# Self attentions of a two-layer decoder: banks for scores by key, order of values and transposed maxima, and fewer filler matmuls

## The diff under test

Units of scores by key get another table of banks: units 0 to 7 use 4 and 5 in turn as before, and units 8 to 15 use 1, 4, 5, 1, 2, 3, 4, 5. A unit waits for the last exponential that used its bank, or for the reduction that frees it. On ScalarE both copies of a pair's maxima come before the first exponential, and the copy for the third quarter moves from VectorE to ScalarE, after six exponentials. On TensorE the second pair's transposes come before the first unit, `values(0, 1)` and the third quarter's transposes before unit 6, and the first `by_query` before `values(2, ...)`, after a wait for the twelfth exponential. Fillers are left out or shortened in s1 and x1, at seven places.

```diff
-            return kc, pair, SELF_S[n % 2] if n < LATE_S else (2, 3, *SELF_S)[(n - LATE_S) % 4]
+            return kc, pair, BY_KEY[n]
...
-        LATE_S = 10
+        BY_KEY = (4, 5) * 4 + (1, 4, 5, 1, 2, 3, 4, 5)
...
# ScalarE
                 pair_with_maxima(0)
-                probabilities(0, 0, 1)
                 pair_with_maxima(1)
-                probabilities(0, 1, 3)
-                act.wait_ge(maxT_filled.sem, maxT_filled.at(L, 3))
-                act.copy(*queries_with_maxima(L, 1)).then_inc(maxT_ready.sem, 1)
-                probabilities(0, 3, 4)
-                for q in range(1, 4):
+                probabilities(0, 0, 4)
+                queries_with_their_maxima(1)
+                probabilities(1, 0, 2)
+                queries_with_their_maxima(2)
+                probabilities(1, 2, 4)
+                for q in range(2, 4):
                     probabilities(q, 0, 4)
...
# VectorE
-                        if (q, t) == (3, 0):
-                            queries_with_their_maxima(2)
...
# TensorE, cross
-                keep_busy(4, OUT[1])
                 if L == "x0":
+                    keep_busy(4, OUT[1])
                     pe.wait_ge(q0_centred, 1)
...
-                keep_busy(6, OUT[1])
                 if L == "x0":
+                    keep_busy(6, OUT[1])
                     pe.wait_ge(weights_centred, 1)
...
                 transposed_maxima(1)
-                keep_busy(4, OB[0])
+                if L == "x0":
+                    keep_busy(4, OB[0])
...
# TensorE, attention
-                keep_busy(28)
+                keep_busy(28 if L == "s0" else 20)
...
-                    if n in (LATE_S, LATE_S + 1):
-                        pe.wait_ge(max_ready.sem, max_ready.at(L, maxima_done(3, T - 1)))
-                    elif n >= 2:
-                        pe.wait_ge(p_ready.sem, p_ready.at(L, n - 1 if n < LATE_S else n - 3))
+                    if at in BY_KEY[:n]:
+                        pe.wait_ge(p_ready.sem, p_ready.at(L, max(m for m in range(n) if BY_KEY[m] == at) + 1))
+                    elif at < 4:
+                        pe.wait_ge(max_ready.sem, max_ready.at(L, maxima_done(3, at // 2)))
...
-                        pe.wait_ge(max_ready.sem, max_ready.at(L, maxima_done(3, T - 1)))
+                        pe.wait_ge(max_ready.sem, max_ready.at(L, maxima_done(3, 0)))
...
-                keep_busy(4, 2)
+                if L == "s0":
+                    keep_busy(4, 2)
...
-                keep_busy(4, SELF_Q[0])
+                if L == "s0":
+                    keep_busy(4, SELF_Q[0])
...
                 scores_by_query(0, 1, (1,))
+                scores_by_query(1, 1, (0,))
                 pe.wait_ge(v_ready.sem, v_ready.at(L, 2 * T))
                 pair_with_maxima(0)
-                scores_by_query(1, 1, (0,))
                 scores_by_query(1, 0, (1,))
-                copied(BY_KEY)
+                copied(BY_KEY_FREE)
+                pair_with_maxima(1)
...
                 scores_by_key(0, 0)
                 scores_by_query(1, 1, (1,))
-                pair_with_maxima(1)
                 scores_by_key(0, 1)
...
                 scores_by_key(1, 1)
+                values(0, 1)
+                with_maxima(2)
                 scores_by_key(1, 2)
-                with_maxima(2)
                 scores_by_query(3, 1)
                 scores_by_key(1, 3)
-                values(0, 1)
                 scores_by_key(2, 0)
...
                 for u in range(4):
                     scores_by_key(3, u)
+                pe.wait_ge(p_ready.sem, p_ready.at(L, 12))
+                for t in range(T):
+                    ins = by_query(0, t)
+                ins.then_inc(oq_filled.sem, 1)
                 values(2, 0)
                 values(2, 1)
-                for t in range(T):
-                    ins = by_query(0, t)
-                ins.then_inc(oq_filled.sem, 1)
                 values(3, 0)
...
-                    keep_busy(8, QB)
+                    keep_busy(4, QB)
```

More of the change, by code:

```diff
@@ L402, in decoder @@
         BUSY = 2
-        LATE_S = 10
+        BY_KEY = (4, 5) * 4 + (1, 4, 5, 1, 2, 3, 4, 5)
         SELF_K, SELF_Q = {"s0": (6, 4), "s1": (4, 1)}, (3, 5, 6)
-        SELF_S, SELF_M = (4, 5), 7
+        SELF_M = 7
         SELF_O, SELF_OQ, SELF_OT = (6, 0), (1, 2, 3), (7, 4)
@@ L726, in pair_with_maxima, with queries_with_their_maxima @@
                     act.copy(*queries_with_maxima(L, 0, pair)).then_inc(maxT_ready.sem, 1)
+                def queries_with_their_maxima(q):
+                    act.wait_ge(maxT_filled.sem, maxT_filled.at(L, q + 2))
+                    act.copy(*queries_with_maxima(L, q)).then_inc(maxT_ready.sem, 1)
                 pair_with_maxima(0)
-                probabilities(0, 0, 1)
                 pair_with_maxima(1)
-                probabilities(0, 1, 3)
-                act.wait_ge(maxT_filled.sem, maxT_filled.at(L, 3))
-                act.copy(*queries_with_maxima(L, 1)).then_inc(maxT_ready.sem, 1)
-                probabilities(0, 3, 4)
-                for q in range(1, 4):
+                probabilities(0, 0, 4)
[4 more added lines that the diff above has]
+                for q in range(2, 4):
                     probabilities(q, 0, 4)
@@ L1503, in by_query @@
                     return pe.transpose(bank(SELF_OQ[n])[:, at:at + 128], oT[:, u, tile * 128:tile * 128 + 128], col("ident"))
-                PAIR0, PAIR1, QUARTER1, BY_KEY, REST = {"s0": (1, 3, 4, 5, 5), "s1": (1, 4, 5, 6, 6)}[L]
+                PAIR0, PAIR1, QUARTER1, BY_KEY_FREE, REST = {"s0": (1, 3, 4, 5, 5), "s1": (1, 4, 5, 6, 6)}[L]
                 def copied(n):
                     pe.wait_ge(by_row_ready.sem, by_row_ready.at(L, n))
-                keep_busy(4, 2)
+                if L == "s0":
+                    keep_busy(4, 2)
                 pe.wait_ge(kz_ready.sem, kz_ready.at(L, 2))
@@ L1560, in attention @@
                     scores_by_key(3, u)
-                values(2, 0)
-                values(2, 1)
+                pe.wait_ge(p_ready.sem, p_ready.at(L, 12))
                 for t in range(T):
@@ L1565, in attention @@
                 ins.then_inc(oq_filled.sem, 1)
+                values(2, 0)
+                values(2, 1)
                 values(3, 0)
```

## What the kernel has to compute

```
def _L1_attn_ref(x, w_q, w_k, w_v, w_o, g):      # s1; 16 heads of 8, 4 key/value heads
    x_norm = _rms_norm(x, g)
    q = (x_norm @ w_q).reshape(b, n, N_HEADS, D_HEAD).transpose(0, 2, 1, 3)
    ...
    q = q * rf
    k = k * rf
    qkt = jnp.einsum('brkqa,bkca->brkqc', q5, k) / scale
    attn = jax.nn.softmax(qkt, axis=-1)
    s = jnp.einsum('brkqc,bkca->brkqa', attn, v)
    ...
    o = s @ w_o
    return s + o
```

## The kernel as it stood

| | before |
|---|---|
| median of 3 timed runs | 113.67 us (113.64 to 113.72) |
| profiled execution | 112.99 us, span 111.2 us on the slowest core |
| granted TensorE clock | 1.0 of full speed (0.999 on one core) |
| TensorE busy | 100.4 us, 90% of the span |
| VectorE busy | 68.6 us, 62% |
| ScalarE busy | 63.1 us, 57% |
| exponentials of the self attentions (line 721) | 32, 17.6 us in all |
| matmuls of `keep_busy` (line 1175) | 76, 20.0 us in all |

### Profiler output for the unedited kernel

One profiled execution on the slowest core, in us unless ns is written; L12 is line 12 of the kernel. 1 busy time (PEld: TensorE's weight loads), 2 busy tenths in 40 slices (PEclk: granted clock), 3 DMA queues, 4 the chain that ended last, 5 costly groups with the idle time before them and its releaser, 6 DMA issues.

```text
span 111.2 us, 2270 instructions; the slowest of 8 cores (110.8 to 111.2 us)
## 1 busy us (share of the span) xinstructions
PE 100.4 (90%) x822; PEld 61.5 (55%) x827; DVE 68.6 (62%) x215; ACT 63.1 (57%) x157; POOL 40.1 (36%) x81
## 2 busy tenths in 40 slices
PE   6997999988879999999999999798999989988991
PEld 2464855435443244568999976424445457435491
DVE  0799476646799994244395367699962645826511
ACT  4165183433477877964764864887879032284170
POOL 7598789999426800002724005000000014000600
DMA  2998999400000000000000000000000000000001
GB/s 80 140 302 261 343 336 310 147 0 6 0 3 0 0 0 0 6 0 0 0 0 0 6 0 3 0 0 0 0 6 0 0 0 0 6 0 0 0 0 47
DMA packets 2314, 5.56 MB, mean 50 GB/s; under 512 B 384, under 2 KB 1152, under 8 KB 2048
## 3 DMA queue, kind: packets, MB, share of 16 engines
q1 hardware_dynamic: 2160, 5.42, 16.5%
q10 hardware_dynamic: 144, 0.01, 0.1%
HBM read 5.30 MB, written 0.13 MB: 49 GB/s over the span
## 4 chain that ended last, share of the span: by engine, by line
PE 56%; DVE 15%; POOL 12%; ACT 8%; issue 3%; DMA 2%; another core or an unknown queue 1%; DVEq 0%; ACTq 0%; POOLq 0%
PE psum L1494 8%; PE psum L1481 7%; PE psum L1617 7%; PE psum L1605 6%; PE psum L1175 4%; PE psum L1443 3%; DMA x<-tokens 2%; DVE qs_s L1061 2%; DVE qs_s L1067 2%; POOL kz_s L484 2%; POOL rstd L458 2%; PE psum L1655 2%; PE psum L1669 2%; ACT P L649 2%; POOL vp_s L484 1%
## 5 line engine op out<-in xcount | busy, mean ns | idle before, releaser
L1175 PE MATMUL psum<-busy 128*128 128x512 bf16 (+1 forms) x76 | 20.0, 361 | 1.0 <-POOL busy L486 1.0
L458 POOL TENSOR_TENSOR rstd<-veps,minus_half 128x1 f32<-128x1 f32 x10 | 5.4, 554 | 40.8 <-DVE veps L817 30.4
L721 ACT ACTIVATE P<-psum 128x512 f32<-128x512 f32 x32 | 17.6, 602 | 3.5 <-PE psum L1481 3.2
L1067 DVE TENSOR_REDUCE qs_s<-psum 128x4 bf16<-128x1024 f32 x12 | 14.2, 1223 | 0.2 <-PE psum L1443 0.2
L1481 PE MATMUL psum<-QM_s,kz_s 128*128 128x256 bf16 (+1 forms) x64 | 11.0, 274 | 0.9 <-ACT QM_s L726 0.7
L1175 PEld LDWEIGHTS psum<-busy 128*128 128x128 bf16 x76 | 8.1, 111 | 6.5 <-issue 2.6
L1443 PE MATMUL psum<-kz_s,QA_s 128*128 128x512 bf16 x29 | 9.4, 381 | 0.8 <-ACT kz_s L668 0.3
L1494 PE MATMUL psum<-P,vp_s 128*32 128x256 f32 x128 | 9.4, 388 | 0.0
L758 ACT ACTIVATE hid<-psum,later 128x256 f32<-128x256 f32 x16 | 6.7, 472 | 4.4 <-PE psum L1605 4.4
L1481 PEld LDWEIGHTS psum<-QM_s,kz_s 128*128 128x128 bf16 (+1 forms) x64 | 4.8, 97 | 7.7 <-issue 2.0
L1617 PE MATMUL psum<-w,hid 128*128 128x128 f32 x64 | 8.3, 276 | 0.0
(11 more groups left out here) (285 smaller groups left out, 201.8 us busy)
## 6 DMA issues: line engine op xcount, KB each, us to landing
w<-expert_w SPq DMA_DIRECT2D x2, 1024.0 KB, 13.1
fw<-mlp_w SPq DMA_DIRECT2D x2, 256.0 KB, 14.4
later<-weights_later SPq DMA_DIRECT2D x1, 487.0 KB, 10.6
mid<-weights_mid SPq DMA_DIRECT2D x1, 457.0 KB, 6.7
later_rows<-bias_rows_later SPq DMA_DIRECT2D x1, 456.0 KB, 8.8
late<-weights_late SPq DMA_DIRECT2D x1, 385.5 KB, 8.1
rows<-bias_rows SPq DMA_DIRECT2D x1, 256.0 KB, 6.8
early<-weights_early SPq DMA_DIRECT2D x1, 192.0 KB, 3.7
```

Source lines behind the costliest of these rows:

```text
L458: pool.tensor_tensor(rstd[:, kind, t:t + 1], veps[:, t:t + 1], minus_half[:, 0, 0:1], ALU.pow).then_inc(rstd_ready.sem, 1)
L721: act.activation(P[:, h:h + 2, kc, :], bank(at).rearrange("p (h s) -> p h s", h=2), ACT.Exp, scale=A["scale"]).then_inc(p_ready.sem, 1)
L1067: dve.tensor_reduce(qs[L][:, h:h + QH, 0], psum[:, 2 * t:2 * t + 2, :].rearrange("p b (h c) -> p (b h) c", c=S), AX.X, ALU.max, negate=Tru ...
L1175: pe.matmul(bank(to)[:, 0:128 * wide].rearrange("p (n c) -> p n c", c=128), busy[:, :], busy[:, :].unsqueeze(1).broadcast_to([128, wide, 1 ...
```

## Forecast, written ahead of the run

It took a loop between ScalarE and TensorE over banks to bound the self attentions. Savings of 0.75 us (s1), about 0.9 (s0) and 0.3 (fillers) summed to 1.9, cut to 1.25: 112.4 us, range 111.6 to 113.2.

## On the chip

Faster: a run takes 1.4% less time than it did.

The changed kernel takes 112.09 us (111.84 to 112.25, 4 runs) where the kernel before took 113.66 us: a ratio of 0.9861, with a 95% interval of 0.9838 to 0.9883, or 1.57 us less. The profiled executions differ by 1.15 us (112.99 and 111.84), their slowest spans by 1.2 us (111.2 and 110.0). The granted clock is 1.00 on all eight cores.

A forecast was written before the change was run, and what follows sets the result against it.

The forecast's parts named there:

- A loop between ScalarE and TensorE bounds the attention, and ScalarE idles for want of a bank: Self attentions: scores by key need a bank freed by an exponential; three of six ScalarE idle times in s1 lack one.
- Ten exponentials at 0.50 us each: Self attentions, after the third copy of maxima: five banks for late units let ten exponentials follow every 0.50 us.
- The last exponential ends 0.44 us earlier in s1 and 0.72 us in s0: End of ScalarE's exponentials: about 86.0 instead of 86.44 us in s1, 46.0 instead of 46.72 in s0.
- The walk: Stepping through s1's new order: first exponential starts at 75.75 us, seventh at about 80.9, last ends at about 86.0.
- The third copy of maxima costs ScalarE 0.59 and 0.37 us: Work added to ScalarE by that copy: some 0.59 us in s1 and 0.37 us in s0.
- The slow side of the forecast: Added copies (0.96 us) and later start (1.0 us) not hidden, old gaps stay: about 114.3 us; chance of slower 0.08.
- The first exponential starts 0.5 us later: Start of ScalarE's exponentials in a self attention: waits for the second pair's maxima, some 0.5 us later.
- The transpose ahead of the values shortens the tail, by 0.31 us in s1 of the 0.75 us and by about 0.2 us in s0: TensorE after s1's last exponential: only one value block of 0.57 us follows, where 0.92 us of work did before.
- Fillers, 0.3 us: Fillers ahead of the first scores and in x1 are on the chain, about 0.2 us each, 0.3 us in all.
- Two thirds of a sum of 1.9 us: Whole kernel: of 1.9 us summed, about two thirds, 1.25 us, expected, as TensorE has almost no idle time there.

## Afterwards

### Why the prediction was right, and where it was not

The kernel became 1.57 us faster where 1.25 us was forecast (112.09 us where 112.4 was). The main cause is TensorE's queue. From about 5 us after the first reduction of a self attention on, TensorE is the engine on the path: the chain of work that ended last in the kernel before lies on it, but for 0.09 us, from 77.31 to 87.40 us in s1. With the change the two self attentions end 0.90 us sooner in sum, and two fillers give 0.46 us more. Moments within an attention are counted below from the start of VectorE's first reduction in it, and it ends where the copy of its second output half starts.

- About 0.46 us of the 0.90 is TensorE's scores coming sooner, most of it a gap closed. Before, TensorE waited 0.20 us in each attention for an exponential, ahead of the seventh unit of scores by key; now a block of value matmuls stands there. TensorE starts its last eight matmuls of scores at 11.24 instead of 11.43 us in s1 and at 11.32 instead of 11.60 in s0, and in every kernel measured the last exponential ends 2.49 to 2.53 us behind that start. The new order needs the third PSUM bank: with the old two banks TensorE waited 0.56 us (s1) and 0.35 us (s0) ahead of the ninth unit, and the two attentions together took as long as before.
- The other 0.43 us is the transpose of the first output half, which went ahead of the last values: put back alone, it cost 0.22 and 0.21 us.
- The bank table alone gave nothing: the kernel took 113.40 us against 113.55, and both attentions what they took before, 14.92 and 15.08 us.

The steps of the prediction, one by one:

- **A loop between ScalarE and TensorE bounds the attention, and ScalarE idles for want of a bank.** This step was wrong for the kernel before. Three of ScalarE's idle times were put down to missing banks. But in s1 the banks of the eighth, ninth and tenth unit, ahead of whose exponentials ScalarE idled 0.22, 0.30 and 0.30 us, had been free for 0.29, 0.69 and 0.76 us when the matmuls of these units started; ahead of the ninth and of the tenth TensorE had eight value matmuls (0.57 us). The loop is real only in the new order: with the old banks the ninth unit came 0.78 us behind the eighth in s1 and 0.57 us in s0, with the third bank 0.22 us. The Trainium skill, "Perfetto Trace Analysis", section "Identifying Performance Opportunities", says that a gap that keeps recurring on the engine that should be full can mean too little SBUF or PSUM for the next tile; these runs agree for the ninth unit in the new order, and show beside it that ScalarE's gaps stay when only the bank is added.
- **Ten exponentials at 0.50 us each.** Right: 0.50 us each in the changed kernel's s1, (5.12 - 0.60) / 9, and 0.52 us in s0, (5.25 - 0.60) / 9.
- **The last exponential ends 0.44 us earlier in s1 and 0.72 us in s0.** This step failed by size, and for the reason above: it ended 0.19 us (13.93 to 13.74) and 0.27 us (14.12 to 13.85) earlier, what TensorE's last scores gained (0.19 and 0.28 us). The walk had charged ScalarE with its own work and given TensorE's queue no time. That the seventh exponential came at 8.62 us and not at the 8.39 that the walk had is not the cause: with the third copy of maxima back on VectorE it came at 8.35, and the last one ended at 13.73 all the same.
- **The third copy of maxima costs ScalarE 0.59 and 0.37 us.** It was priced as added work; on the path it cost nothing. With the copy put back on VectorE, ScalarE began the ten exponentials 0.27 us sooner in s1 and ended them at the same time. The slow side of the forecast rested on this cost, and it did not arise.
- **The first exponential starts 0.5 us later.** True in s1 (2.68 to 3.22 us) and half of that in s0 (3.08 to 3.34), without harm: in s1 the fourth had ended at 6.32 us (78.83 - 72.51) and now ends at 5.63 us (77.63 - 72.00), since four run without a gap.
- **The transpose ahead of the values shortens the tail, by 0.31 us in s1 of the 0.75 us and by about 0.2 us in s0.** Right in kind, and the size too large in s1: 0.22 and 0.21 us. It is not free ahead of the values either. There it delays them by 0.22 us, where between them it cost 0.44.
- **Fillers, 0.3 us.** Too little, and one of them was the wrong one: fillers taken out alone gave 0.46 us, 0.22 ahead of s1's first scores and 0.24 ahead of x1's. The one that the chain that ended last in the kernel before lists behind x1's first transposes, with 0.22 us, gave 0.00; without it TensorE waits for ScalarE's copy instead. The clock stayed at 1.00, so these seven were not needed to hold it up.
- **Two thirds of a sum of 1.9 us.** The trace shows 0.90 + 0.46 = 1.36 us, 0.72 of it. The discount was for TensorE's lack of idle time, and that is what the runs found to set the pace. But its size was a guess, and that the time came out close is in part luck: attentions 1.65 us in the raw sum and 0.90 us measured, fillers 0.3 us and 0.46 us measured.

What stays open: that the value block closes the gap ahead of the seventh unit is read from the traces; TensorE's moves (the second pair's transposes, `values(0, 1)`, the third quarter's transposes) were tried together only. The remaining 0.2 us between the trace's 1.36 and the timed 1.57 us is within the interval and is not explained by anything in the traces.

### What to carry to other kernels

Before naming a loop between two engines as the bound, look whether the chain that ended last passes through both; here it ran through TensorE alone, though ScalarE was the engine whose gaps were seen. A buffer is worth something only where the work that would use it stands at the head of its engine's queue: look at when the buffer came free and at which instructions lie between the late one and the one before it, and change banks and order together. To price a move between engines, walk every in-order queue that feeds the stretch, not only that of the engine whose gaps are seen; work that is added to an engine with gaps may cost nothing, and work taken from it may gain nothing. A filler that the chain of waits lists is worth its time only if nothing else ends with it; the event that the next instruction waits for has to be looked up.

### What the runs showed of the hardware

- Counted from an event inside the kernel, a stretch of 15 us repeats within 0.03 us on all cores and in all kernels that share its code, while the same cores began s0 up to 2.4 us apart. In the kernel with the old table of banks and the new order, two cores were late from the first stage on. The same four matmuls there, on a late core and then on one in time:

```profile
8.38 1.91 PE L1219 MATMUL psum<-xnT,second 128*128 128x256 f32 x4
...
6.90 1.03 PE L1219 MATMUL psum<-xnT,second 128*128 128x256 f32 x4
```

  The late core has its matmuls at this slower pace until about 10 us, the one in time until about 4 us (fillers of 512 columns start 0.43 us apart, then 0.22), though the rows of the granted clock say 1.00 on both; from line 1238 on, its work stands 2.28 us later (12.34 against 10.06 us). Why is not shown.

- The releaser in brackets can name an engine that had long finished. With the new table of banks in the old order, VectorE's copy ended at 82.86 us, the unit said to wait for it began at 83.30, and TensorE's own value matmuls had filled the time.

- Two transposes of 128x128 f32 cost TensorE 0.44 us between two blocks of 16 value matmuls and 0.22 us between the scores and the values.
